# First six output pairs of an attention loop normalised in transposed form through DRAM

## What was changed

The first six of the eight pairs (SENT = 6) go another way. ScalarE's copy of the output bank is sent by GpSimd's DMA to DRAM; the denominators come back as 128 x 32 and the outputs as 64 x 512; VectorE takes the reciprocal of the denominators at the end of the odd group after the pair's successor began; GpSimd's DMAs send these to DRAM and bring them back spread over the 8 rows of each head; GpSimd multiplies into `attnT`. The last two pairs are treated as before, and the fourth column block is still turned on PE.

```diff
@@ -48,6 +48,7 @@
     BASE = [P // HALVES * h for h in range(HALVES)]
     SLOTS = 4
     SCALE = float(HD) ** -0.5
+    SENT = NG // 2 - 2
     assert (P, T, TB, G, DC, CAP, NG % SLOTS) == (128, 512, 4, 4, 2, P, 0)
 
 
@@ -57,6 +58,8 @@
     kx_dram = nc.dram_tensor("kx_scratch", (NG, ROWS, T), F32, kind="Internal").ap()
     routed_dram = nc.dram_tensor("routed_scratch", (E * CAP, D + TAGS), F32, kind="Internal").ap()
     x1_dram = nc.dram_tensor("x1_scratch", (S, D), F32, kind="Internal").ap()
+    o_dram = nc.dram_tensor("o_scratch", (SENT, P, T), F32, kind="Internal").ap()
+    rec_dram = nc.dram_tensor("rec_scratch", (SENT, 2, G, T), F32, kind="Internal").ap()
 
     with ExitStack() as ctx:
         def sb(name, shape, dt):
@@ -161,6 +164,8 @@
         h2_at = 2 * (E - 1) * CHUNK + HALF // B
         h2x = wbuf[:, h2_at:h2_at + NT * (D + TAGS)].rearrange("p (t d) -> p t d", t=NT)
         h2 = h2x[:, :, 0:D]
+        o_rows, rec_rows = (attn[:, k].rearrange("p q t -> p (q t)") for k in range(2))
+        den = attn[:, 2, 0, 0:G * 2 * T // P]
         attnT = [wbuf[:, h2_at - 2 * T:h2_at - T], wbuf[:, h2_at - T:h2_at],
                  wbuf[:, h2_at + NT * (D + TAGS):h2_at + NT * (D + TAGS) + T], pbuf[:, 2 * G * T - T:]]
         ga_bo = attnT[2].rearrange("p (b d) -> p b d", b=B)
@@ -243,8 +248,10 @@
         h2_norm, rT_saved, gate_tagged = map(
             sem, ("h2_norm", "rT_saved", "gate_tagged"))
         w_in = [sem(f"w_in{k}") for k in range(2)]
-        aT_done, aT_by_dve, aT_by_act, wo_done = map(
-            sem, ("aT_done", "aT_by_dve", "aT_by_act", "wo_done"))
+        aT_done, aT_by_pool, aT_by_act, wo_done = map(
+            sem, ("aT_done", "aT_by_pool", "aT_by_act", "wo_done"))
+        o_out, den_in, rec_done, rec_out, rec_in = map(
+            sem, ("o_out", "den_in", "rec_done", "rec_out", "rec_in"))
         var2_done, rstd2_done, h2_done, h2T_done, h2T_by_dve, h2T_by_act = map(
             sem, ("var2_done", "rstd2_done", "h2_done", "h2T_done", "h2T_by_dve", "h2T_by_act"))
         logits_done, gate_sub, gate_exp, onehot_done, count_done = map(
@@ -296,8 +303,8 @@
                     next_tile(("exp", g, j, i))
                     if (j, i) == TURN_AT and g + 1 < NG:
                         next_tile(("shift", g + 1))
-                if j == 1 and g > 0 and g % 2 == 0:
-                    next_slot(("out", g // 2 - 1))
+                if j == 1 and g == 2 * (SENT + 1):
+                    next_slot(("out", SENT))
         next_slot(("out", NG // 2 - 1))
 
         def exps_taken_to(g, j):
@@ -507,6 +514,30 @@
                 for t in range(b * TB, (b + 1) * TB):
                     nc.gpsimd.tensor_tensor(xres[:, t], xres[:, t], ga_bo[:, b], ALU.add).then_inc(xg_done, 1)
                     pool.wait_ge(xg_done, t + 1)
+            def send_out(pair):
+
+                half = slice(P // 2 * (pair % 2), P // 2 * (pair % 2 + 1))
+                by_row = o_dram[pair].rearrange("(i r) t -> i r t", r=P // G)[:, 0:WIDE].rearrange(
+                    "i (e r) t -> e i r t", e=2)
+                pool.wait_ge(o_saved, pair + 1)
+                pool.dma_start(o_dram[pair], osb[:]).then_inc(o_out, 16)
+                pool.wait_ge(o_out, 16 * (pair + 1))
+                for e in range(2):
+                    pool.dma_start(den[e * P // 2:(e + 1) * P // 2, :],
+                                   by_row[e, :, HD].rearrange("i (c t) -> i c t", c=P // G // 2)).then_inc(den_in, 16)
+                    pool.dma_start(o_rows[half][e * G * HD:(e + 1) * G * HD], by_row[e, :, 0:HD]).then_inc(rec_in, 16)
+                pool.wait_ge(rec_done, pair + 1)
+                pool.dma_start(rec_dram[pair].rearrange("e i t -> (e i t)").rearrange("(p t) -> p t", p=P),
+                               den[:]).then_inc(rec_out, 16)
+                pool.wait_ge(rec_out, 16 * (pair + 1))
+                pool.dma_start(rec_rows[half], rec_dram[pair].rearrange("e i t -> (e i) t").unsqueeze(1).to_broadcast(
+                    [2 * G, HD, T])).then_inc(rec_in, 16)
+                pool.wait_ge(rec_in, 16 * 3 * (pair + 1))
+                nc.gpsimd.tensor_tensor(attnT[pair // 2][half], o_rows[half], rec_rows[half],
+                                        ALU.mult).then_inc(aT_by_pool, 1)
+                pool.wait_ge(aT_by_pool, pair + 1)
+
+            send_out(0)
             nc.gpsimd.memset(zeros_row[:], 0.0).then_inc(zeros_done, 1)
             pool.wait_ge(zeros_done, 1)
 
@@ -517,6 +548,8 @@
 
             pool.dma_start(routed_dram.rearrange("(p e) d -> p e d", p=P),
                            zeros_row[:].unsqueeze(1).to_broadcast([P, E, D + TAGS])).then_inc(routed_zero, 16)
+            for pair in range(1, SENT):
+                send_out(pair)
 
             for b in range(B):
 
@@ -636,6 +669,8 @@
             def save_o(pair):
 
                 act.wait_ge(pv_done, 2 * TB * (pair + 1))
+                if 0 < pair <= SENT:
+                    act.wait_ge(o_out, 16 * pair)
                 nc.scalar.copy(osb[:], o_bank[:]).then_inc(o_saved, 1)
 
             for g in range(NG):
@@ -659,7 +694,7 @@
                 nc.scalar.activation(e_b, e_b, ACT.Exp).then_inc(gate_exp, 1)
 
             gate_exps(0)
-            act.wait_ge(aT_done, 4)
+            act.wait_ge(aT_done, 1)
             nc.scalar.copy(attnT[3], bank[0][:]).then_inc(aT_by_act, 1)
             act.wait_ge(cols_saved, 1)
             act.wait_ge(h2T_done, DC + 1)
@@ -794,7 +829,7 @@
                 o = from_bank.rearrange("p (q i c) -> p q i c", q=TB, i=G)
                 dens = o[:, :, :, 0:WIDE].rearrange("p q i (e c) -> p q i e c", e=2)[:, :, :, :, HD]
                 nc.vector.reciprocal(rden[:], dens).then_inc(rden_done, 1)
-                dve.wait_ge(rden_done, pair + 1)
+                dve.wait_ge(rden_done, pair + 1 - SENT)
                 for e in range(2):
                     u = (2 * pair + e) % SLOTS
                     last = nc.vector.tensor_tensor(
@@ -822,8 +857,11 @@
                             take_max(*maxima_of(g, j), i)
                     if j == 0 and g + 1 < NG:
                         split_max(g + 1)
-                    if j == 1 and g > 0 and g % 2 == 0:
-                        norm(g // 2 - 1, max_pair[slot_no_of["out", g // 2 - 1] % 2][:, 0, :])
+                    if j == 1 and g == 2 * (SENT + 1):
+                        norm(SENT, max_pair[slot_no_of["out", SENT] % 2][:, 0, :])
+                    if j == TB - 1 and g % 2 == 1 and 0 < g // 2 <= SENT:
+                        dve.wait_ge(den_in, 32 * (g // 2))
+                        nc.vector.reciprocal(den[:], den[:]).then_inc(rec_done, 1)
 
             for g in range(NG - 1):
                 period(g)
@@ -904,9 +942,6 @@
                 nc.vector.tensor_tensor(g_one[:, 7, ts], number, over, ALU.add).then_inc(slot_kept, 1)
 
 
-            for c in range(DC):
-                dve.wait_ge(aT_done, c + 1)
-                nc.vector.tensor_copy(attnT[c], bank[c][:]).then_inc(aT_by_dve, 1)
             dve.wait_ge(cols_done, 1)
             nc.vector.tensor_copy(h2_cols[:].rearrange("p a b c -> p (a b c)"),
                                   bank[2][:, 0:2 * B * DC]).then_inc(cols_saved, 1)
@@ -914,8 +949,6 @@
             row_stats(range(2))
             residual(1, [2])
             norm_stats(0, var2_done, 1, taken=2)
-            dve.wait_ge(aT_done, 3)
-            nc.vector.tensor_copy(attnT[2], bank[1][:]).then_inc(aT_by_dve, 1)
             normalise(0, h2, rstd2_done, h2_norm)
             dve.wait_ge(cols_saved, 1)
 
@@ -1206,22 +1239,18 @@
             def first_batch(piece):
 
                 if piece == 0:
-                    pe.wait_ge(slot_taken, slot_no_of["out", NG // 2 - 2] + 1)
+                    pe.wait_ge(slot_taken, slot_no_of["out", SENT] + 1)
                     pe.wait_ge(cols_in, 16)
                     nc.tensor.transpose(bank[2][:, 0:2 * B * DC], cols_rows,
                                         ident[0:2 * B * DC, 0:2 * B * DC]).then_inc(cols_done, 1)
-                    for c in range(DC):
-                        transpose_attn(c, c)
                 elif piece == 1:
                     pe.wait_ge(wo_scaled, B)
-                    pe.wait_ge(aT_by_dve, DC)
+                    pe.wait_ge(aT_by_pool, 2 * DC)
                     wo_product(0, 3)
                 elif piece == 2:
                     pe.wait_ge(cols_saved, 1)
                     wo_product(1, 2)
-                    transpose_attn(2, 1)
                 elif piece == 4:
-                    pe.wait_ge(aT_by_dve, DC + 1)
                     transpose_h2(0)
                 elif piece == 5:
                     pe.wait_ge(x1_done, 2)
@@ -1251,9 +1280,9 @@
                         values(g, j - 1)
                     elif g > 0:
                         values(g - 1, TB - 1)
-                    if j == 1 and g > 0 and g % 2 == 0:
-                        n = slot_no_of["out", g // 2 - 1]
```

(5 more changed lines are left out.)

## The computation

```python
B, T, D = 2, 512, 256            # the shapes that setup_inputs gives
HQ, HKV, HD = 32, 8, 8           # G = HQ // HKV = 4
scores = einsum('bhqd,bhkd->bhqk', Q, K) / sqrt(HD)
w = softmax(scores)
attn = einsum('bhqk,bhkd->bhqd', w, V)
out = attn.transpose(0, 2, 1, 3).reshape(b, t, D)
x = x + ga * (out @ Wo.T + bo)
```

## Where the time went without the edit

| what | value |
|---|---|
| median of 3 runs | 332.65 us (329.88 to 332.71) |
| the profiled execution: own time, span | 328.26 us, 326.5 us |
| busy, share of the span: PE / VectorE / ScalarE / GpSimd | 93% / 70% / 51% / 30% |
| chain that ended last, by engine | PE 82%, VectorE 12%, issue 2%, ScalarE 2%, GpSimd 1% |
| chain, largest lines | L1114 20%, L1140 18%, L1103 10% (all PE, attention) |
| maxima on VectorE (L774), 128 of them | 150.5 us busy, 1219 ns each, 14.7 us idle before them |

### Its profile

The page is one execution under the profiler, slowest core; times in us unless marked ns, Lnnn a source line. Parts: engine busy times, 40 slices in busy tenths (PEclk is TensorE's granted clock), DMA queues, the critical chain, the costliest instruction groups (busy, mean ns, idle before and its releaser), DMA issues.

```text
span 326.5 us, 4736 instructions
## 1 busy us (share of the span) xinstructions
PE 303.2 (93%) x1743; PEld 160.0 (49%) x1743; DVE 229.2 (70%) x369; ACT 165.5 (51%) x320; POOL 98.1 (30%) x100
## 2 busy tenths in 40 slices
PE   7689887999999999999999999999987799999991
PEld 4342343333334334334343343345455599999990
DVE  6845889899999989999999899724657513223321
ACT  1013314678777887887878878874510022111110
POOL 6470769438995000000000000000005743222231
PEclk9799997899999999999999999999997999999997
DMA  7707625676445743354335422401204159000100
GB/s 225 270 11 231 189 68 149 242 259 183 141 129 185 217 145 81 135 179 139 93 129 179 142 82 89 132 2 47 84 0 162 58 143 318 30 31 32 32 29 27
DMA packets 25408, 40.95 MB, mean 125 GB/s; under 512 B 3429, under 2 KB 17029, under 8 KB 25258
## 3 DMA queue, kind: packets, MB, share of 16 engines
q1 hardware_dynamic: 23098, 33.70, 32.8%
q0 software_dynamic: 2288, 6.96, 6.6%
HBM read 30.28 MB, written 10.53 MB: 125 GB/s over the span
## 4 chain that ended last, share of the span: by engine, by line
PE 82%; DVE 12%; issue 2%; ACT 2%; POOL 1%; POOLq 0%; DVEq 0%; ACTq 0%
PE bank L1114 20%; PE bank L1140 18%; PE max_pair L1103 10%; PE max_pair L1365 9%; PE bank L1380 8%; DVE sb_negmax L774 5%; PE bank L1026 2%; PE max_pair L1161 1%; PE bank L1326 1%; DVE sb_probs L720 1%; PE bank L1034 1%; PE max_pair L1188 1%; PE max_pair L1147 1%; PE max_pair L997 1%; PE bank L1042 1%
## 5 line engine op out<-in xcount | busy, mean ns | idle before, releaser
L774 DVE TENSOR_REDUCE sb_negmax<-max_pair 128x2 f32<-128x1024 f32 x128 | 150.5, 1219 | 14.7 <-PE max_pair L1103 14.6
L648 ACT ACTIVATE sb_probs<-bank 128x512 f32<-128x512 f32 x256 | 134.0, 604 | 37.0 <-PE bank L1114 36.6
L1114 PE MATMUL bank<-sb_qx,sb_kx 64*128 64x512 f32 x256 | 88.6, 473 | 0.9 <-ACT sb_probs L648 0.9
L1114 PEld LDWEIGHTS bank<-sb_qx,sb_kx 64*128 64x128 f32 x256 | 36.0, 187 | 69.6 <-ACT sb_probs L648 62.4
L1140 PE MATMUL bank<-sb_probs,sb_vx 128*18 128x512 f32 x512 | 68.3, 605 | 0.5
L1103 PE MATMUL max_pair<-sb_kx,sb_qx 62*128 62x512 f32 x256 | 57.1, 437 | 2.7 <-DVE sb_negmax L774 2.6
L525 POOL TENSOR_TENSOR sb_rstd<-sb_rstd,sb_minus_half 128x4 f32<-128x4 f32 x2 | 2.1, 1028 | 142.1 <-DVE sb_rstd L715 142.1
L1103 PEld LDWEIGHTS max_pair<-sb_kx,sb_qx 62*128 62x128 f32 x256 | 25.1, 188 | 16.8 <-DVE sb_negmax L774 9.9
L676 ACT ACTIVATE sb_late<-max_pair 128x512 f32<-128x512 f32 x16 | 9.6, 597 | 41.1 <-PE max_pair L1365 41.1
L1365 PE MATMUL max_pair<-sb_attn,sb_experts 128*128 128x128 f32 x256 | 29.8, 275 | 0.6 <-DVE sb_attn L951 0.6
L1365 PEld LDWEIGHTS max_pair<-sb_attn,sb_experts 128*128 128x128 f32 x256 | 29.5, 192 | 1.0 <-issue 0.7
(11 more groups left out here) (169 smaller groups left out, 276.3 us busy)
## 6 DMA issues: line engine op xcount, KB each, us to landing
sb_experts<-w_in SPq DMA_DIRECT2D x16, 1024.0 KB, 5.5
sb_qx<-qx_scratch SPq DMA_DIRECT2D x32, 128.0 KB, 2.3
sb_kx<-kx_scratch SPq DMA_DIRECT2D x32, 64.0 KB, 2.1
qx_scratch<-sb_experts POOLq DMA_DIRECT2D x3, 512.0 KB, 5.1
routed_scratch<-sb_experts POOLq DMA_DIRECT2D x1, 1040.0 KB, 6.8
sb_probs<-routed_scratch SPq DMA_DIRECT2D x8, 130.0 KB, 2.5
sb_x<-x_in SPq DMA_DIRECT2D x2, 512.0 KB, 4.7
sb_experts<-wmod_in SPq DMA_DIRECT2D x1, 1024.0 KB, 8.1
```

What stands on the lines that cost most here:

```text
L648: nc.scalar.activation(probs[:, j % 2, i, :], exp_bank[n % 3][:], ACT.Exp, scale=SCALE).then_inc(tile_taken, 1)
L774: nc.vector.tensor_reduce(negmax[:, g % 2, :, i, j], max_pair[n % 2][:], AX_X, ALU.max, negate=True).then_inc(slot_taken, 1)
L1114: nc.tensor.matmul(exp_bank[n % 3][:], kx[rows_h, g % SLOTS, j * P:(j + 1) * P].bitcast(F32R), qx[rows_h, g % SLOTS, i // HALVES, :].bitca ...
```

## Timing with the edit

The kernel now needs 5.0% more time.

| | before | after |
|---|---|---|
| median of all executions | 331.26 us (328.91 to 332.71, 4 runs) | 345.66 us (345.35 to 346.84, 4 runs) |
| ratio, 95% interval | | 1.0505 [1.0472, 1.0538] |
| profiled execution: own time, span | 328.26 us, 326.5 us | 345.69 us, 344.0 us |
| third copy of the shifts to last copy of the output (ScalarE, the attention loop) | 70.59 to 237.85: 167.3 us | 70.86 to 251.75: 180.9 us |
| from there to the end of the span | 88.7 us | 92.2 us |

The kernel became 5% slower.

The account below looks back on a forecast made before the run. The prediction took PE, nearly full in the attention loop, with VectorE close behind, as the bound. From 332.65 us it took 5 us of gain and added 10 us of stop and clock: about 337.5 us, between 332.5 and 343.

Parts of the forecast that it names:

- The direction: Whole kernel: slower, about 337.5 us; chance 0.67 of slower by over 1%, 0.1 of faster by over 1%.
- the first stop: Attention loop, first pair: VectorE stands some 9.5 us for denominators, PE stops about 1 us later; cost 9 us.
- ScalarE's copy of the second pair: Attention loop: ScalarE's next output copy, at 102.05 us, waits for the first pair's write inside the same stop; nothing extra.
- Half clock after the stop: Attention loop, behind the first pair's stop: 1 us more if PE's granted clock falls.
- The later rounds: Attention loop, rounds after the second pair: over 20 us a round, so they should fit; no cost.
- first term: Attention loop, second pair: may be just late behind the zeros on the same queue; nothing put into the sum.
- Second term: End of the program, GpSimd's last drain: the prediction claimed nothing and put no time there.
- Third term: PE's chain: 5 us gained, 3.5 us from six output turnings, about 1.5 us from turnings of normalised tiles.
- The base: Whole kernel before the change: taken as 332.65 us, the start of the sum.

## Review

### Why the prediction was wrong

**The measured outcome.** The kernel took 345.66 us, a ratio of 1.0505 to the kernel before, so about 16.6 us more. Its main cause: VectorE runs its program in order and came to the reciprocals of the first two pairs before their denominators had been to DRAM and back. It stood 10.2 us and then 3.7 us, PE with its two score buffers stopped with it, and half clock followed each stop. The two groups took 10.3 and 4.1 us more than before. With only the reciprocals and their wait taken away, and all transfers left in place, the attention loop fell from 180.9 to 167.7 us, where it was 167.3 us before. With GpSimd's program put in another order, so that the first three pairs were sent and loaded in time and the zeros were written last, the same work took 329.66 us, a ratio of 0.9993. A drain on GpSimd (an instruction at the end of its program, before the engines meet) adds 3.4 us.

**What was right.** The direction, and the first stop. It was forecast from GpSimd's last addition to the residual and VectorE's place in its program as a wait of some 9.5 us; it measured 10.18 us. The denominators were expected at about 108.5 us and came at 108.6 us; that this is so close is in part luck, as the write started 0.9 us later than forecast (102.23 us) and took 1.0 us less (2.38 us against 3.4 us). ScalarE's copy of the second pair waited for the same write, inside the same stop; with VectorE's reciprocals and wait taken away (336.08 us), ScalarE's wait of 3.1 us came out from behind it. Half clock after the stop was also expected, for 1 us. The later rounds were expected to fit, and the last four did; with the first two rounds in time, though, the third was 2.7 us late.

**Where the sum failed, first term.** The prediction said that the second pair "may be just late too, behind the zeros written on the same queue", and put nothing for it into the sum. This is the step that failed most. It cost 3.7 us of waiting, and its group took 4.1 us more than before: the second pair's write took 9.97 us behind 1040 KB of zeros, and its load of the denominators 5.62 us, where the first pair's took 2.38 and 2.46 us. With the zeros moved behind all rounds this wait was gone and the kernel took 340.10 us (ratio 1.038 instead of 1.0505). The Trainium skill, DMA: Bandwidth & Descriptors, section "SWDGE vs HWDGE vs iDMA", says that only one queue is allocated for the transfers that GpSimd issues. The trace agrees: from the issue of this transfer of 256 KB, 0.84 us after the zeros, to GpSimd's next issue it took 10.3 us, and 5.5 us with the zeros moved away. The first stop also hid most of the second pair's lateness: with the first stop alone removed, by sending the first pair early, VectorE needed the second pair some 12 us sooner and waited 11.8 us for it, and the kernel still took 339.82 us.

**Second term: the end of the program.** Nothing in the sum stood for it. GpSimd's last drain was 2.61 us before and is 6.03 us in every kernel that has the 42 new transfers, whatever their order. With the transfers added to the kernel before, on data that nobody waits for, the drain was 6.03 us as well, and the time rose by 1.24% [0.84, 1.63].

**Third term: the gain.** It was put at 5 us, 3.5 us for the turnings of the output and 1.5 us for the turnings of the normalised tiles. With the first three pairs sent in time and no waits left the loop was 4.2 us shorter than before (163.1 against 167.3 us): 3.6 us in the six groups that lost a turning of the output (1.1, 0.6 and four times about 0.5 us), the rest at its end. That is close; but 3.4 us go into the drain, and no gain was measured even where every round is in time (0.9993 [0.995, 1.0037]).

**What is left.** Against the kernel with the first three pairs in time, where no group stops, the group with the first stop is 11.4 us longer (forecast 10 us), the one with the second 4.6 us (forecast nothing), and the rest of the loop 1.8 us. Some 0.9 us of these 1.8 lie in the last group, where the granted clock fell without a stop in both traces; no experiment takes this apart.

**The base.** The sum began at 332.65 us; by the ratio the kernel before stands at 345.66 / 1.0505, about 329 us. This went the other way and hid part of the shortfall: the cost was forecast as 5 us and was 16.6 us.

### What to carry to other kernels

Where an engine in the main loop is given a step that waits for a round trip started by another engine, compare, for the first rounds one by one, the time when the waiting engine reaches the step with the time when the other engine's program gets to the start of it; here an average over all rounds hid that the first were late. A wait that is taken away early makes the next need come earlier (3.7 us of waiting became 11.8 us here), so the rounds have to be followed until one has slack. Price transfers on GpSimd also by what stands ahead of them in the same queue (10.3 us to the next issue here, 5.5 us without the zeros), and by the end of the program (3.4 us of drain here).

### What the runs showed of the hardware that was not expected

GpSimd's drain at the end of the program was longer with more work sent through GpSimd: 2.61 us with 2288 packets on its queue, 6.03 us with 4784, and the same 6.03 us in all seven kernels that have the 42 further transfers. Nothing is moved in that time. Whether the packets, the issues or the six products that come with them set its length was not tried.

PE's clock was lost to a short stop too. In the changed kernel's second stop PE stood 2.63 us before its next scores, and the granted clock was at 0.51 from 136.1 to 142.5 us; a step of value products took 1.91 us in place of 1.05 us. The Trainium skill, TensorE: Matmul & The Clock Gate, section "What's actually happening", has these two levels and says that which one is granted follows how busy PE has been; the rows here show the fall behind both stops, at 0.50 for 110.0 to 114.5 us after 9.1 us of standing. It also fell once in the attention loop without a stop:

```profile
247.00:252.00 5.00, 5.00 (x23) 1.79 (x23) 1.48 (x3) 0.25 (x1) 0.00 (x0) 0.66 0.02 3
```

In the window before it, from 240 to 247 us, the clock was at 1.00 and PE busy for 6.83 of 7 us. The last group took 24.76 us in this trace, and 23.15 us with the zeros moved behind all rounds, where the clock stayed at 1.00. With the first three pairs in time it fell in this place too (0.50 from 234 to 237 us), and the group took 23.85 us. What sets this off is not shown.
